# Last attention stage of a fused vision-text model: key and query tiles of 128, 128 and 17 instead of three of 91, in a ring of PSUM bank pairs

**Profile.** The page is one execution under the profiler, slowest core; times in us unless marked ns, Lnnn a source line. Parts: engine busy times, 40 slices in busy tenths (PEclk is TensorE's granted clock), DMA queues, the critical chain, the costliest instruction groups (busy, mean ns, idle before and its releaser), DMA issues. The chain is left out here.

```text
span 5663.7 us, 99769 instructions
## 1 busy us (share of the span) xinstructions
PE 4386.4 (77%) x26575; PEld 2865.2 (51%) x26575; DVE 3787.5 (67%) x9299; ACT 2479.5 (44%) x5698; POOL 594.0 (10%) x928
## 2 busy tenths in 40 slices
PE   6999788400289886777788776787799898799998
PEld 5777566300155554555555554555455555454554
DVE  4555333588788787777667774555777777567777
ACT  1222333575333333677777773222466666510110
POOL 0111000000000001000000001111111111122221
PEclk9999899755689998677777878888799999899999
DMA  2222233589744443322222223555333333311111
GB/s 82 74 75 70 97 138 138 187 253 356 276 132 122 126 133 87 80 69 71 72 72 72 72 67 99 155 157 151 96 90 91 89 90 94 89 45 50 53 53 34
DMA packets 380379, 616.99 MB, mean 109 GB/s; under 512 B 43574, under 2 KB 310388, under 8 KB 380276
## 3 DMA queue, kind: packets, MB, share of 16 engines
q1 hardware_dynamic: 367956, 614.35, 36.5%
q0 software_dynamic: 12320, 1.40, 0.2%
HBM read 345.02 MB, written 269.21 MB: 108 GB/s over the span
## 5 line engine op out<-in xcount | busy, mean ns | idle before, releaser
L1670 DVE TENSOR_REDUCE e_neg<-ps 91x1 f32<-91x273 f32 x1536 | 571.8, 427 | 137.0 <-PE ps L1491 129.6
L1603 ACT ACTIVATE e_probT<-ps 91x273 f32<-91x273 f32 x1536 | 491.6, 392 | 291.3 <-PE ps L1491 290.5
L1218 PE MATMUL ps<-k_downT,f_o 128*91 128x256 f32 x1152 | 260.8, 386 | 456.7 <-DVE f_o L1126 456.6
L2346 PE MATMUL ps<-m_we,m_xT 128*128 128x512 f32 x1104 | 505.6, 602 | 0.0
L1218 PEld LDWEIGHTS ps<-k_downT,f_o 128*91 128x91 f32 x1152 | 183.4, 161 | 525.8 <-issue 457.7
L1489 PE MATMUL ps<-c_mask_kq,c_identb 91*91 91x91 bf16 x1536 | 323.4, 241 | 105.6 <-ACT g_probT L1603 73.2
L1491 PE MATMUL ps<-e_k,e_q 96*91 96x273 bf16 x1536 | 344.0, 306 | 62.6 <-DMA e_k<-s_parts 27.9
L1491 PE MATMUL ps<-g_q,g_k 102*91 102x273 bf16 (+5 forms) x1536 | 328.2, 294 | 50.0 <-DVEq L1676 49.2
L2281 DVE SCALAR_TENSOR_TENSOR m_acc<-ps,m_weight,m_acc 128x256 f32<-128x256 f32 x552 | 257.4, 480 | 117.5 <-PE ps L2346 103.9
L1491 PE MATMUL ps<-e_q,e_k 128*91 128x273 bf16 x1536 | 285.6, 290 | 39.3 <-DMA e_q<-e_shift 37.4
L2346 PEld LDWEIGHTS ps<-m_we,m_xT 128*128 128x128 f32 x1104 | 203.1, 192 | 212.0 <-issue 194.8
(11 more groups left out here) (306 smaller groups left out, 9694.1 us busy)
## 6 DMA issues: line engine op xcount, KB each, us to landing
s_gate<-b_gu SPq DMA_DIRECT2D x32, 819.0 KB, 4.6
s_up<-b_gu SPq DMA_DIRECT2D x32, 819.0 KB, 6.1
c_g<-s_gate SPq DMA_DIRECT2D x32, 819.0 KB, 7.2
s_gated<-c_g SPq DMA_DIRECT2D x32, 819.0 KB, 8.7
d_g<-s_gated SPq DMA_DIRECT2D x32, 819.0 KB, 10.2
d_u<-s_up SPq DMA_DIRECT2D x32, 819.0 KB, 10.4
s_o<-d_o SPq DMA_DIRECT2D x32, 819.0 KB
f_o<-s_o SPq DMA_DIRECT2D x32, 819.0 KB, 4.4
```

Of the source, the lines that this page charges most:

```text
L1218: last = nc.tensor.matmul(ps[0:R, t // 2, (t % 2) * D:(t % 2 + 1) * D], o[:, u, k, t * R:(t + 1) * R], downT[:, k, :], start=(k == 0), sto ...
L1603: nc.scalar.activation(probT[0:R, p % 8, b, :], src, ACT.Exp, scale=float(HD) ** 0.5 if kinds[h] == COS else 1.0)\
L1670: last = nc.vector.tensor_reduce(neg[:, u, t, h:h + 1], src, AX.X, ALU.max, negate=True)
L2346: last = nc.tensor.matmul(ps[0:R, EBANK[m % 4], :], xT[:, u, k, t * R:(t + 1) * R], we[:, k, 2 * p:2 * p + 2, :].rearrange("p e d -> p (e ...
```

**Old kernel.**

- time, median of 3: 5,672.37 us (5,671.71 to 5,673.27)
- the profiled execution: 5,665.37 us, span 5,663.7 us
- TensorE busy in the span: 4,386.4 us (77%)
- VectorE busy: 3,787.5 us (67%)
- ScalarE busy: 2,479.5 us (44%)
- GpSimd busy: 594.0 us (10%)
- the attention stage "e": first maximum at 4,008.8 us, last one starting at 4,904.8 us

**Task.**

```python
q = (x @ Wq + bq).reshape(B, S, H, Dh)
k = (x @ Wk + bk).reshape(B, S, H, Dh)
v = (x @ Wv + bv).reshape(B, S, H, Dh)
scores = jnp.einsum('bqhd,bkhd->bhqk', q, k) / jnp.sqrt(jnp.float32(Dh))
attn = jax.nn.softmax(scores, axis=-1)
ctx = jnp.einsum('bhqk,bkhd->bqhd', attn, v).reshape(B, S, D)
```

**Patch.** The last layer's attention gets a function of its own, `attention_full`. The 273 tokens are tiled as 128, 128 and 17, for queries in the looks and for keys in the mains. The two whole tiles of a head go to a pair of banks and are reduced, or exponentiated, by one instruction over both. The 17-row remnants of four heads go to four bands of 32 columns in one bank, with one maximum and one exponential for the four. Looks and mains share one ring of three bank pairs (banks 0 to 5). Shifts are made in two portions of eight heads instead of three of six, four and six; GpSimd spreads the remnants' maxima so that a matmul with a stacked identity turns them. `phase_g1` writes the values in tiles of 128, 128 and 17 as well. The core of the diff:

```diff
@@ -884,6 +884,10 @@
 HD1 = HD + 1
 VW = 2 * HD
 RP = 128
+GROUPS = H // 4
+WHOLE = 256
+REST = T - WHOLE
+KEYS = (128, 128, REST)
...
+def attention_full(nc, c, ps, NB, parts_dram, v_dram, ctx_dram):
...
+        WIDE = NT * 128
+        DEEP = SLOTS * HD
+        UNITS = 5
+        HALF = H // 2
+        PAIR = ((0, 2), (2, 4), (4, 6))
+        SUM, TURNED = 6, 7
+        LOADS = 16 * 2 * len(RUNS)
+        LAID = 16 * PARTS
...
+        neg = sb("neg", [128, 2, 2, 2, 8])
+        neg_rest = sb("neg_rest", [128, 2, 2, 2])
+        neg_spread = sb("neg_spread", [128, 2, 2, 2, 4])
+        shift = sb("shift", [8, 2, 2, PARTS, T], BF16)
+        rest = sb("rest", [8, 2, 2, T])
+        probT = sb("probT", [128, 2, 4, 2, T])
+        probR = sb("probR", [128, 2, T])
+        oT = sb("oT", [128, 2, WIDE])
...
+            def load_v(n, u):
+                sp.dma_start(vp[:, u].rearrange("p t h w -> p t (h w)"),
+                             v_dram[n, 0:WHOLE].rearrange("(t p) w -> p t w", p=128)).then_inc(v_loaded[u], 16)
+                for a in range(4):
+                    sp.dma_start(vrest[32 * a:32 * a + REST, u, :, a, :],
+                                 v_dram[n, WHOLE:T].rearrange("p (g a w) -> p g a w", a=4, g=GROUPS)[:, :, a])\
+                        .then_inc(v_loaded[u], 16)
...
+            def spread(n, u, p):
+                pool.wait_ge(S["looked"].sem, S["looked"].at(n, 2 * UNITS * (p + 1)))
+                pool.sem_inc(passed, 1)
+                nc.gpsimd.tensor_tensor(neg_spread[:, u, p], neg_rest[:, u, p].unsqueeze(2).to_broadcast([128, 2, 4]),
+                                        block_mask[:].unsqueeze(1).to_broadcast([128, 2, 4]), ALU.mult)\
+                    .then_inc(S["spread"].sem, 1)
+
+            def lay(n, u, p):
+                pool.wait_ge(S["lo"].sem, S["lo"].at(n, p + 1))
+                pool.sem_inc(passed, 1)
+                for part in range(PARTS):
+                    pool.dma_start(q[DEEP + part:DEEP + part + 1, u, p * HALF:(p + 1) * HALF, :],
+                                   shift[:, u, p, part, :]).then_inc(laid[u][p], 16)
...
+            def look(u, h, bank):
+                for t in range(2):
+                    last = nc.tensor.matmul(ps[:, bank + t, 0:T], q[0:DEEP, u, h, t * 128:(t + 1) * 128],
+                                            k[0:DEEP, u, h, :], start=True, stop=True)
+                last.then_inc(S["look"].sem, 1)
+
+            def main(u, h, bank):
+                for t in range(2):
+                    last = nc.tensor.matmul(ps[:, bank + t, 0:T], k[:, u, h, t * 128:(t + 1) * 128],
+                                            q[:, u, h, :], start=True, stop=True)
+                last.then_inc(S["s"].sem, 1)
+
+            def look_rest(u, g, bank):
+                for a in range(4):
+                    last = nc.tensor.matmul(ps[32 * a:32 * a + REST, bank, 0:T], q[0:DEEP, u, 4 * g + a, WHOLE:T],
+                                            k[0:DEEP, u, 4 * g + a, :], start=True, stop=True,
+                                            tile_position=(0, 32 * a))
+                last.then_inc(S["look"].sem, 1)
+
+            def main_rest(u, g, bank):
+                for a in range(4):
+                    last = nc.tensor.matmul(ps[32 * a:32 * a + REST, bank, 0:T], k[:, u, 4 * g + a, WHOLE:T],
+                                            q[:, u, 4 * g + a, :], start=True, stop=True,
+                                            tile_position=(0, 32 * a))
+                last.then_inc(S["s"].sem, 1)
+
+            def turn(n, u, p):
+                pe.wait_ge(S["spread"].sem, S["spread"].at(n, p + 1))
+                pe.wait_ge(S["out"].sem, S["out"].at(n, -1) if p else S["out"].at((n[0], n[1] - 1), 1))
+                for t in range(2):
+                    nc.tensor.transpose(ps[0:8, TURNED, t * 128:(t + 1) * 128], neg[:, u, p, t, :], c["ident"][:])
+                nc.tensor.matmul(ps[0:8, TURNED, WHOLE:T], neg_spread[:, u, p].rearrange("p g a -> p (g a)"),
+                                 stacked[:], start=True, stop=True).then_inc(S["turn"].sem, 1)
+
+            def combine(n, u, i, g, t):
+                if t == 0:
+                    if g == 0:
+                        pe.wait_ge(v_loaded[u], 80 * (i + 1))
+                    pe.wait_ge(S["exp"].sem, S["exp"].at(n, UNITS * g + 4))
+                    pe.wait_ge(S["oT"].sem, S["oT"].at(n, g))
+                if t == 2:
+                    pe.wait_ge(S["exp"].sem, S["exp"].at(n, UNITS * g + 5))
+                for a in range(4):
+                    last = nc.tensor.matmul(ps[32 * a:32 * a + VW, SUM, 0:T],
+                                            vrest[:, u, g, a, :] if t == 2 else vp[:, u, t, 4 * g + a, :],
+                                            probR[:, g % 2] if t == 2 else probT[:, g % 2, a, t, :],
+                                            start=(t == 0), stop=(t == NT - 1), tile_position=(0, 32 * a))
+                if t == 2:
+                    last.then_inc(S["pv"].sem, 1)
+
+            def turn_back(n, u, g, shifts):
+                pe.wait_ge(S["oT"].sem, S["oT"].at(n, g + 1))
+                pe.wait_ge(S["out"].sem, S["out"].at(n, g))
+                if shifts is not None:
+                    pe.wait_ge(S["rest"].sem, S["rest"].at(*shifts))
+                for t in range(NT):
+                    last = nc.tensor.transpose(ps[:, TURNED, t * 128:(t + 1) * 128],
+                                               oT[:, g % 2, t * 128:(t + 1) * 128], c["ident"][:])
+                last.then_inc(S["back"].sem, 1)
+
+            def body(i, b, posts=True, mains=True, pres=True):
+                post, now, then = (i, b - 1), (i, b), (i, b + 1)
+                pu, u, tu = (b - 1) % 2, b % 2, (b + 1) % 2
+                pi, mi, ti = i + (b - 1) // 2, i + b // 2, i + (b + 1) // 2
+
+                def looked(y):
+                    pe.wait_ge(S["looked"].sem, S["looked"].at(then, y))
+
+                def emptied(y):
+                    pe.wait_ge(S["exp"].sem, S["exp"].at(now, y))
+
+                for g in range(GROUPS):
+                    y, h = UNITS * g, 4 * g
+                    if pres and g % 2 == 0:
+                        pe.wait_ge(qk_loaded[tu][g // 2], LOADS * (ti + 1))
+                    if mains and g % 2 == 0:
+                        pe.wait_ge(laid[u][g // 2], LAID * (mi + 1))
+                    if mains and not pres and g == 0:
+                        pe.wait_ge(S["looked"].sem, S["looked"].at(now))
+
+                    if pres:
+                        looked(y - 1)
+                        look(tu, h, PAIR[0][0])
+                    if mains:
+                        emptied(y - 1)
+                        main(u, h, PAIR[1][0])
+                    if g >= 2 and mains:
+                        turn_back(now, u, g - 2, (then, 1) if g == 3 and pres else None)
+                    if g < 2 and posts:
+                        turn_back(post, pu, g + 2, (now, 2) if g == 1 and mains else None)
+
+                    if pres:
+                        looked(y)
+                        emptied(y)
+                        look(tu, h + 1, PAIR[2][0])
+                    if mains:
+                        if pres:
+                            looked(y + 1)
+                        emptied(y)
+                        main(u, h + 1, PAIR[0][0])
+                    if g == 0 and mains:
+                        turn(now, u, 1)
+                    if g == 2 and pres:
+                        turn(then, tu, 0)
+                    if g >= 1 and mains:
+                        combine(now, u, mi, g - 1, 0)
+                    if g == 0 and posts:
+                        combine(post, pu, pi, 3, 0)
+
+                    if pres:
+                        if mains:
+                            emptied(y + 1)
+                        else:
+                            looked(y + 1)
+                        look(tu, h + 2, PAIR[1][0])
+                    if mains:
+                        if pres:
+                            looked(y + 2)
+                        emptied(y + 1)
+                        main(u, h + 2, PAIR[2][0])
+                    if g >= 1 and mains:
+                        combine(now, u, mi, g - 1, 1)
+                    if g == 0 and posts:
+                        combine(post, pu, pi, 3, 1)
+
+                    if pres:
+                        if mains:
+                            emptied(y + 2)
+                        else:
+                            looked(y + 2)
+                        look(tu, h + 3, PAIR[0][0])
+                    if mains:
+                        if pres:
+                            looked(y + 3)
+                        emptied(y + 2)
+                        main(u, h + 3, PAIR[1][0])
+                    if g >= 1 and mains:
+                        combine(now, u, mi, g - 1, 2)
+                    if g == 0 and posts:
```

(123 more changed lines are left out.)

167 lines of the change are left out of this document (added).

**Forecast.** TensorE and VectorE were taken as tied in the attention stage. Score matmuls 120 us, waits about 60 us and a few from fewer transposes were summed as about 5,672 - 175: 5,497 us, range 5,430 to 5,590; faster 0.95.

**After the run.** New time over old: 0.9658, so faster.

The changed kernel took 5,475.42 us (median of 4, 5,467.50 to 5,483.97) beside 5,672.04 us for the one before (median of 4): 196.6 us less, ratio 0.9658, 95% interval 0.9639 to 0.9677. The attention stage itself shrank by more than that.

| stretch | before | after | difference |
|---|---|---|---|
| start to the first matmul of `phase_g1` | 3,456.8 | 3,466.8 | +10.0 |
| from there to the first queries or keys as parts | 23.3 | 23.5 | +0.2 |
| from the first to the last of those parts (all 32 batch elements) | 500.3 | 523.5 | +23.2 |
| from there to the first look | 27.9 | 37.9 | +10.0 |
| first look to the last division: the stage | 917.5 | 688.8 | -228.7 |

What follows compares the result with a forecast made beforehand.

Steps and rivals of the forecast that it cites:

- tied: In the last attention stage, TensorE busy 91 to 93 of every 100 us and VectorE 77 to 79, with waits between them.
- The score matmuls: Attention stage, TensorE: 16 full and eight narrow banded matmuls replace 24, 4.9 to 4.0 us a group, saving 120 us.
- The waits given back: Attention stage: of TensorE's waits for maxima (187.9 us) and laid-down shifts (67.6 us), about 60 us are saved.
- VectorE's maxima at 5.1 us a group: Attention stage: twelve maxima of 427 ns become four of about 713 ns and one of 427, 5.1 to 3.3 us a group.
- the exponentials went from 3.8 to 2.9 us and not from 4.7: Attention stage: twelve exponentials of 392 ns become four of about 615 and one of 392, 4.7 to 2.9 us.
- The values stay as they are: Claimed that the values, like the transposes of results, stay as they are; no time was charged for them.
- The way to the other side: Single ring: score pairs wait for maximum and exponential in turn, 0.5 us four times a group, 256 us, 5,753 us; slower 0.03.

**Why the prediction was right in its total and not in its parts.**

**The main cause.** The kernel became 197 us faster because, in its last attention stage, VectorE, TensorE and ScalarE got fewer pieces of work to do and to wait for. The stage went from 917.5 to 688.8 us. With twelve maxima of 273 columns put back into the changed kernel, and nothing else, it took 129 us longer; with 24 full score matmuls for every four heads put back, 65 us longer; with both and the twelve exponentials back, the stage took 872.4 us, 184 of its 229 us. The remaining 45 us stay with the new order (one ring of bank pairs, two shift portions instead of three, fewer handovers), which was not split further; the exponentials were not put back alone either. The 129 and the 184 are upper figures: the work that was put back stood in a row on one bank, and TensorE's matmuls waited 56.2 us for that bank in 700 us of the stage with the maxima back, against 0.4 us in 700 us of the changed kernel.

**What bounds the stage.** The prediction called TensorE and VectorE tied, and neither was full. The kernel before took 7.2 us for a group of four heads. The changed kernel with all 24 full score matmuls back took 5.9 us, with TensorE busy for 98 of 100 us; and VectorE's old work came to about 5.5 us a group (77 of 100 us). The rest of the 7.2 us went in waits for one another: over the stage the weight loads waited 187.9 us for maxima, and VectorE's maxima 129.2 us for scores. TensorE's 92 of 100 busy us hid some of that: a full score matmul is listed with 285 to 306 ns, but where nothing holds the next one it starts 117 to 127 ns later (medians, 4,100 to 4,700 us, in both kernels), so a stall of up to some 160 ns, by these figures, does not show as idle time. The prediction also took its 91 to 93 us from two stretches; over the eight full 100 us from 4,100 us TensorE was busy for 87 to 93, VectorE for 73 to 79, and the clock was 0.95 to 1.00.

Taking work out of the kernel before gained little. Maxima halved in width gained 11 us, and moved columns cut for a third of the score matmuls gained nothing that can be measured; both together gained 18. An earlier shift portion gained 6. Two causes are seen. With the maxima cut, weight loads waited 58.3 us for maxima instead of 149.4, and scores 47.5 us for laid-down shifts instead of 26.8 (700 us of the stage): relief on one engine moved into the next wait. And the granted clock fell from 0.99 to 0.96 with the maxima cut, 0.93 with the columns cut and 0.90 with both, which took back part of the gain; how much each took was not separated.

**The score matmuls: 120 us by the prediction.** Their busy time fell by 129 us, from 629.6 to 500.2, as forecast from the rows: remnants in four bands take 77 ns each where the value products' 84 was assumed. But busy time is not price: the full matmuls put back cost 65 us, about half. The 205 ns that the prediction charged for a full one are its share of overlapping busy time. By the distance between starts it is 117 to 127 ns for a full one and about 45 for a remnant (eight in the 0.36 us from 4,423.41 us in the lines below), so eight a group make some 75 us. Dividing busy time by the count is nearer than the mean duration, and still far off.

**The waits given back: 60 us.** This is the term that was mis-sized. The rows showed 187.9 us of weight loads waiting for maxima, and the prediction priced maxima and shifts together at 60 us, without a working. Of the 229 us, 65 are the price of the matmuls, so up to 164 belong to this term and the new order; twelve maxima put back were worth up to 129. They are mostly a cost in waits and not in VectorE's time: with them back VectorE worked 5.4 us of a group of 6.4, and the changed kernel's group takes 5.4. Sum of the stage: 175 forecast (its two terms add up to 180), 229 measured. The prediction also put VectorE's maxima at 5.1 us a group, twelve times 427 ns. They overlap: 571.8 us over 128 groups is 4.5, and the changed kernel's 426.3 us is 3.3, so 1.1 us a group was saved and not 1.8; in the same way the exponentials went from 3.8 to 2.9 us and not from 4.7. The durations behind it were near: 713 ns forecast and 723 measured for a maximum over 546 columns, 615 and 627 for an exponential.

**"The values stay as they are."** Wrong, and it hid the miss above. The change also moves the values' tiles in the phase ahead from 91 to 128 rows. Their matmuls and the weight loads, by the groups of before and after:

```profile
L1976 PE MATMUL ps<-p_wv,p_xT 128*91 128x256 f32 x384 | 145.9, 557 | 1.2 <-ACT p_xT L1871 1.2
...
L1976 PEld LDWEIGHTS ps<-p_wv,p_xT 128*91 128x91 f32 x384 | 90.2, 245 | 48.5 <-issue 8.5 <-ACT p_xT L1871 1.0
```

```profile
L2454 PE MATMUL ps<-p_wv,p_xT 128*128 128x256 f32 x256 | 118.7, 644 | 1.5 <-ACT p_xT L2348 1.5
L2454 PEld LDWEIGHTS ps<-p_wv,p_xT 128*128 128x128 f32 x256 | 79.6, 326 | 24.8 <-issue 5.6 <-ACT p_xT L2348 2.0
...
L2454 PE MATMUL ps<-p_wv,p_xT 128*17 128x256 f32 x128 | 46.5, 503 | 0.0
```

The count stays at 384, of which 128 are remnants of 17 rows that take 503 ns all the same, without bands, and the whole ones became longer: 145.9 us of busy time became 165.2. The phase got 23 us longer. It took 494 to 500 us from first to last part in seven profiled kernels with the old tiles, and 523 to 525 in four with the new. The edit was not run by itself, so that these matmuls are the cause of the 23 us is argued from their 19 us and not shown. Entering the stage costs 10 us more: GpSimd fills the ones in k only after VectorE's fills are through, and the loads wait for that.

```profile
4022.40 0.95 POOL L1862 MEMSET e_vrest<- 128x1024 f32 x1
...
4037.91 7.38 POOL L1864 MEMSET e_k<- 32x8736 bf16 x1 [14.55 <-DVE e_probR L2138]
4045.31 1.28 SPq L1798 DMA_DIRECT2D e_q<-s_parts  x3
```

So 229 us gained and 33 given back come to about the 197 measured (the rest, unchanged phases, moved by 10 and by -3 in the profiled executions). The forecast of 5,497 us was only 22 us off because two misses had opposite signs, 54 us too little for the stage and 33 us forgotten outside it: that part is luck.

**The way to the other side.** One ring for looks and mains was to stall each pair behind a maximum and an exponential. It did not: TensorE was busy for 97 of 100 us, and the stage became shorter by 229 us. The other score pair, a block of value products or a transpose stand between a pair's matmul and its next use, as one group of the changed kernel shows:

```profile
4421.17 0.41 PE L1916 MATMUL ps<-e_k,e_q 96*128 96x273 bf16 x2
...
4421.42 0.40 PE L1922 MATMUL ps<-e_q,e_k 128*128 128x273 bf16 x2
4421.62 0.73 DVE L2143 TENSOR_REDUCE e_neg<-ps 128x2 f32<-128x546 f32 x1 [0.28 <-PE ps L1916]
...
4421.75 0.67 PE L1957 MATMUL ps<-e_probT,e_vp 128*32 128x273 f32 x8
...
4423.41 0.31 PE L1928 MATMUL ps<-e_k,e_q 96*17 96x273 bf16 x4
...
4423.53 0.31 PE L1935 MATMUL ps<-e_q,e_k 128*17 128x273 bf16 x4
...
4423.77 0.41 PE L1916 MATMUL ps<-e_k,e_q 96*128 96x273 bf16 x2
```

**Weight loads.** Full loads of 128 stationary columns took 99 ns on average, in looks and in mains, those of 91 columns 123 and 124, all in bf16, so the wider tile costs nothing at that place. The Trainium skill, "TensorE: Matmul & The Clock Gate", section "Weight-path perf modes — Fast Weight Load (FWL) and DoubleRow", says that the fast weight load is on when there are 128 weights and the type is not fp32; the trace agrees for bf16, and with fp32 the load of 128 columns in the values' matmuls was the longer one, 326 ns against 245 for 91.

**What to carry to other kernels.**

Where two engines wait for one another, price a change by both: relieving one alone may gain a small part of what the pair gains (here 11 us for the maxima and nothing measurable for the columns, against 229 for the stage). Look at the granted clock before reading what a cut gained. Where it fell, putting the work back into the faster kernel is the cleaner price, as long as the work goes back where it stood: in a row on one bank it adds a wait of its own. Price a matmul by the distance between starts and not by busy time. When tiles change for one stage, cost the stage ahead that must write them, and the fills before the first load.

**What was not expected of the hardware.**

Taking work off TensorE made the kernel slower. With a third of the score matmuls of the old stage shrunk to 17 by 17 columns, the granted clock between 4,100 and 4,800 us fell from 0.99 to 0.76 and the kernel took 133 us more. In slices of 20 us it started 159 to 165 matmuls at full clock, and 106 to 112 where the clock was 0.50 to 0.55. With only the moved columns cut the clock was 0.93, and with only VectorE's maxima cut 0.96. The changed kernel, with no more score matmuls of full size than that, held 0.99 over 4,100 to 4,700 us, and the one that waited for twelve maxima held 1.00, with TensorE busy for only 84 of 100 us. Which difference between the two keeps the clock up (whole 128-column tiles, fewer small matmuls between large ones, the shorter group) was not settled.
